# The last pair's projection, residual and LN2 placed inside the MLP rounds of the pair before it

## The diff under test

The four idle score banks become linear banks 3 to 6. The projection of the last pair runs in round 1 of the preceding pair's MLP (one half ahead of fc2, one behind it), the transposes for the residual behind fc2 of round 2, those for LN2 behind fc2 of round 5. ScalarE, VectorE and GpSimd get the matching work at the matching places of their programs: ScalarE's two modulations behind gelu 1 and gelu 6, VectorE's rounding of the LN2 result behind the last fc1, GpSimd's power behind remainder 4. In `back`, the first fc1 of the last pair comes first, and the output transposes of the preceding pair follow it.

```diff
--- before.py
+++ after.py
@@ -904,6 +904,8 @@
         lin = [ps(f"lin{i}") for i in range(3)]
         scb = [ctx.enter_context(nc.psum_tensor(f"t_scb{i}", [P, SIDES, 512], F32)) for i in range(SC)]
         avb = ps("avb")
+        lin += [scb[i][:, s] for i in range(SC) for s in range(SIDES)]
+        LIN = len(lin)
 
         w0_hi = sb("w0_hi", [P, C, 3 * D], F32R)
         w0_lo = sb("w0_lo", [P, C, 3 * D], F32R)
@@ -948,8 +950,8 @@
         g_lo = sb("g_lo", [P, 2, T], F32R)
 
         mr0_full, mr0_free = sem("mr0_full"), sem("mr0_free")
-        full = [sem(f"lin_full{i}") for i in range(3)]
-        free = [sem(f"lin_free{i}") for i in range(3)]
+        full = [sem(f"lin_full{i}") for i in range(LIN)]
+        free = [sem(f"lin_free{i}") for i in range(LIN)]
         mx_full, mx_free, sc_full, exped, av_full, av_free = (
             sem("mx_full"), sem("mx_free"), sem("sc_full"), sem("exped"), sem("av_full"), sem("av_free"))
         w0_in = [sem(f"w0_in{i}") for i in range(C * 3 * D // W_CHUNK)]
@@ -970,14 +972,15 @@
         passed = sem("passed")
 
 
-        nothing = {i: 0 for i in range(3)}
+        nothing = {i: 0 for i in range(LIN)}
         prelude = Banks(uses_of("F"), nothing)
         first_ = Banks(uses_of("FMO"), prelude.after(1))
         second_ = Banks(uses_of("FBMO"), first_.after(1))
         middle_ = Banks(uses_of("XFBMO"), second_.after(1))
         last_ = Banks(uses_of("XBMO"), middle_.after(STEPS - 3))
-        tail_ = Banks(uses_of("XB"), last_.after(1))
-        final_ = Banks(uses_of("X"), tail_.after(1))
+        tail_ = Banks([("proj0", 3), ("proj1", 4), ("xa0", 5), ("xa1", 6), ("ln2_0", 3), ("ln2_1", 4), ("xb0", 5), ("xb1", 6)]
+                      + [x for x in uses_of("B") if x[0][:2] == "fc"], last_.after(1))
+        final_ = Banks([("xb0", 3), ("xb1", 4)], tail_.after(1))
 
         class Kind:
 
@@ -1025,6 +1028,7 @@
         MR_AT = 4
         MR_AFTER = MAXES * (MR_AT + 2)
         RESTS = (4, 6, 8, 10)
+        PROJECT_AT, MID_AT, LN2_AT = 1, 2, 5
 
         def staged(k):
 
@@ -1363,6 +1367,16 @@
                                 next_begins()
                         if front and k == 1 and j == MR_AT:
                             max_rows(kind, t + 1, 0)
+                        if not front and j == PROJECT_AT:
+                            if k == 0:
+                                pe.wait_ge(exped, UNITS * (t + 1))
+                            project(TAIL, t, k)
+                        if not front and j == MID_AT and k == 1:
+                            for i in range(2):
+                                x_mid_back(TAIL, t, i)
+                        if not front and j == LN2_AT and k == 1:
+                            for c in range(C):
+                                ln2(TAIL, t, c)
                     mlp(kind, t - 1, extra)
                 elif front:
                     some(MR_AFTER - MAXES)
@@ -1372,14 +1386,10 @@
 
             def back(t):
                 kind = TAIL
+                fc1(kind, t, 0)
                 for oc in range(C):
-                    project(kind, t, oc)
-                for i in range(2):
-                    x_mid_back(kind, t, i)
+                    LST.read(pe, f"fc2_{oc}")
                 x_out_back(kind, t - 1)
-                for c in range(C):
-                    ln2(kind, t, c)
-                fc1(kind, t, 0)
                 mlp(kind, t, lambda j, k: None)
                 for oc in range(C):
                     kind.read(pe, f"fc2_{oc}")
@@ -1631,11 +1641,12 @@
                 for i in range(2):
                     add_x(kind, f"xa{i}", t, i)
                 norm_stats(xres[:, t % PAIRS], 1, t, st3)
+                normalise(xres[:, t % PAIRS], 1, t, rstd3, xh, xh3_ready)
+                LST.full(dve, f"fc1_{J - 1}")
+                round_h3(kind, t)
                 for i in range(2):
                     add_x(kind, f"xb{i}", t - 1, i)
                 load_m3b(t)
-                normalise(xres[:, t % PAIRS], 1, t, rstd3, xh, xh3_ready)
-                round_h3(kind, t)
                 for i in range(2):
                     add_x(FINAL, f"xb{i}", t, i)
 
@@ -1667,7 +1678,7 @@
                 for c in range(C):
                     modulate(kind, f"ln2_{c}", c, h3, m3a, 2, 3)
 
-            def gelus(kind, n, far, renew=None):
+            def gelus(kind, n, far, renew=None, following=None):
 
                 if far:
                     for i in range(2):
@@ -1683,6 +1694,10 @@
                     if renew is not None:
                         for k in ROUNDED_BESIDE.get(j, ()):
                             round_weights(renew, k)
+                    if following is not None and j == PROJECT_AT:
+                        project(TAIL, following)
+                    if following is not None and j == LN2_AT + 1:
+                        ln2(TAIL, following)
 
             ROUNDED_BESIDE = {3: (0,), 4: (1,), 5: (2,), 6: (3, 4), 7: (5, 6)}
 
@@ -1734,7 +1749,7 @@
                         ln2(kind, t - 1)
                 o_copy(t, 2 * G - 1)
                 if back:
-                    gelus(kind, t - 1, far, renew)
+                    gelus(kind, t - 1, far, renew, None if front else t)
                 if front:
                     exp(t + 1, 0)
                 if back:
@@ -1744,8 +1759,6 @@
 
             def back(t):
                 kind = TAIL
-                project(kind, t)
-                ln2(kind, t)
                 gelus(kind, t, True)
                 fc2_out(kind, t)
 
@@ -1837,11 +1850,14 @@
                     back_gelu(kind, t - 1, range(2))
                 back_o(kind, t)
                 if back:
-                    back_gelu(kind, t - 1, range(2, J), renew)
+                    back_gelu(kind, t - 1, range(2, MID_AT + 3), renew)
+                if not front:
+                    power(1, t, st3, rstd3)
+                if back:
+                    back_gelu(kind, t - 1, range(MID_AT + 3, J), renew)
 
             def back(t):
                 kind = TAIL
-                power(1, t, st3, rstd3)
                 back_ln2(kind, t)
                 back_gelu(kind, t, range(J))
```

## The computation

```python
y = modulate(layernorm(x), cond)                # LN1
q, k, v = split(y @ w_qkv + b_qkv)              # 16 heads of 16
o = softmax(q @ k.T * dh**-0.5) @ v
x = x + gate1(cond) * (o @ w_proj + b_proj)     # projection, residual
z = modulate(layernorm(x), cond)                # LN2
x = x + gate2(cond) * (gelu(z @ w_fc1 + b_fc1) @ w_fc2 + b_fc2)
```

## Baseline

| what | us |
|---|---|
| median of 3 runs | 2039.96 (2038.58 to 2047.83) |
| profiled execution | 2037.34 |
| its span | 2035.6 |
| PE busy in the span | 1853.8 (91%) |
| VectorE busy | 1379.2 (68%) |
| ScalarE busy | 1039.9 (51%) |
| GpSimd busy | 829.4 (41%) |
| mean granted clock of TensorE | 0.953 |

### Profiler output for the unedited kernel

The page is one execution under the profiler, slowest core; times in us unless marked ns, Lnnn a source line. Parts: engine busy times, 40 slices in busy tenths (PEclk is TensorE's granted clock), DMA queues, the critical chain, the costliest instruction groups (busy, mean ns, idle before and its releaser), DMA issues.

```text
span 2035.6 us, 39682 instructions
## 1 busy us (share of the span) xinstructions
PE 1853.8 (91%) x13176; PEld 1358.9 (67%) x13176; DVE 1379.2 (68%) x2522; ACT 1039.9 (51%) x1591; POOL 829.4 (41%) x700
## 2 busy tenths in 40 slices
PE   7988897478999999999999999998999999999996
PEld 6777676356666666667666666666666666666664
DVE  6887887667667666766777666765677667666621
ACT  3555553034555655456545655564556554664463
POOL 2566663322434334433534343443344334333332
PEclk8898999678999999999999999999999999999997
DMA  4200100754235522553355423551465225532600
GB/s 144 78 28 28 56 18 5 124 65 55 30 46 63 63 33 32 79 64 43 76 60 63 55 30 43 64 63 35 48 111 65 31 34 64 63 44 29 107 12 21
DMA packets 100794, 110.62 MB, mean 54 GB/s; under 512 B 13528, under 2 KB 91624, under 8 KB 100456
## 3 DMA queue, kind: packets, MB, share of 16 engines
q1 hardware_dynamic: 100712, 109.55, 36.5%
HBM read 28.09 MB, written 4.24 MB: 16 GB/s over the span
## 4 chain that ended last, share of the span: by engine, by line
PE 54%; DVE 13%; issue 7%; ACT 4%; SPq 1%; DMA 1%; DVEq 1%; POOL 0%; ACTq 0%; POOLq 0%
PE t_lin L1097 7%; PE t_avb L1191 6%; PE t_lin L1101 6%; PE t_lin L1098 6%; DVE t_mx L1494 6%; PE t_scb L1153 5%; PE t_lin L1238 4%; PE t_scb L1180 4%; PE t_lin L1239 3%; PE t_lin L1244 3%; ACT t_prob L1706 2%; PE t_lin L1117 2%; DVE t_h L1462 2%; PE t_lin L1201 1%; PE t_lin L97 1%
## 5 line engine op out<-in xcount | busy, mean ns | idle before, releaser
L1494 DVE TENSOR_REDUCE t_mx<-t_scb 128x4 f32<-128x1024 f32 x384 | 450.9, 1215 | 118.5 <-PE t_scb L1153 118.5
L1706 ACT ACTIVATE t_prob<-t_scb 128x1024 f32<-128x1024 f32 x384 | 377.6, 1036 | 260.5 <-PE t_scb L1180 260.0
L1760 POOL TENSOR_TENSOR t_g_lo<-t_gl,t_g_hi 128x512 fp32r<-128x512 f32 x192 | 247.0, 1286 | 432.4 <-ACT t_gl L1682 432.4
L1681 ACT ACTIVATE t_g_hi<-t_lin,t_bias 128x512 fp32r<-128x512 f32 x192 | 131.9, 687 | 457.5 <-PE t_lin L1101 457.5
L1760 POOL TENSOR_TENSOR t_h_lo<-t_h,t_h_hi 128x512 fp32r<-128x512 f32 x144 | 189.4, 1333 | 383.2 <-DVE t_h_hi L1448 224.6
L1097 PE MATMUL t_lin<-t_h_hi,t_w_hi 128*128 128x512 f32 x576 | 246.3, 428 | 6.8 <-DVE t_h_hi L1453 2.5
L1098 PE MATMUL t_lin<-t_h_hi,t_w_lo 128*128 128x512 f32 x576 | 229.0, 397 | 0.0
L1191 PE MATMUL t_avb<-t_prob,t_vaug 128*32 128x256 f32 x3072 | 206.2, 386 | 1.2 <-ACT t_oe L1710 1.2
L1153 PE MATMUL t_scb<-t_kp,t_qp 49*128 49x256 f32 x1536 | 160.1, 321 | 36.0 <-DVE t_mx L1494 22.2
L1238 PE MATMUL t_lin<-t_g_hi,t_w_hi 128*128 128x512 f32 x384 | 170.7, 445 | 23.1 <-DVE t_h L1462 23.1
L1153 PEld LDWEIGHTS t_scb<-t_kp,t_qp 49*128 49x128 f32 x1536 | 111.1, 195 | 113.9 <-issue 56.6
(11 more groups left out here) (184 smaller groups left out, 3569.3 us busy)
## 6 DMA issues: line engine op xcount, KB each, us to landing
t_qp<-t_qk_hi SPq DMA_DIRECT2D x192, 128.0 KB
t_kp<-t_qk_hi SPq DMA_DIRECT2D x192, 128.0 KB
t_qp<-t_qk_lo SPq DMA_DIRECT2D x96, 128.0 KB
t_kp<-t_qk_lo SPq DMA_DIRECT2D x96, 128.0 KB
g_adj<-in_adj SPq DMA_DIRECT2D x8, 880.0 KB, 4.6
t_prob<-in_tw SPq DMA_DIRECT2D x21, 256.0 KB, 3.6
xres<-in_x SPq DMA_DIRECT2D x8, 512.0 KB, 5.2
out_x<-xres SPq DMA_DIRECT2D x8, 512.0 KB, 3.1
```

The source lines that it names most:

```text
L1494: v.tensor_reduce(mx[:, b, :, p], scb[u % SC][:].rearrange("p s (i k) -> p s i k", i=BT), AX_X, ALU.max).then_inc(mx_free, 1)
L1706: a.activation(prob[:, r:r + SIDES], scb[u % SC][:], ACT.Exp).then_inc(exped, 1)
L1760: g.tensor_tensor(lo, src, hi.bitcast(F32), ALU.subtract).then_inc(done, 1)
```

## Timing with the edit

The edit hardly moved the run time (-0.32%).

The changed kernel takes 2034.57 us, the median of 20 runs (2027.08 to 2042.28); the kernel before, in 20 runs beside it, 2043.09 us (2031.5 to 2049.58). The ratio is 0.9968, 95% interval [0.9955, 0.9982]: 0.32% faster, some 6.5 us, with an interval of 3.7 to 9.2 us. This ratio, like those of the experiments, is not the quotient of the two medians; the medians lie 8.52 us apart, inside that interval too. The time lies inside the range that was given.

What follows compares the result with a forecast made beforehand. Rounds were taken as bound by a TensorE and ScalarE ring, 3.02 us each. Removing 15.7 us of serial work, giving back 8.3 and winning 1.2 by the clock made 8.6 us: 2031.4 us, range 2027 to 2036.5.

Steps and rivals of the forecast that it cites:

- the range that was given: Whole kernel: a time between 2027 and 2036.5 us, given as 8 times in 10.
- What the rounds give back: MLP rounds of the pair before the last: 6.7 us in round 1, 0.8 us per transpose block, together 8.3 us.
- The denser stretch should also keep the clock up: Last MLP: its lowered clock costs up to 1.7 us; 1.2 us was counted as won.
- the sum: Last 80 us: 15.7 us removed, 8.3 us back, 1.2 us won by the clock; 8.6 us, 0.42%.
- The term for round 2: Round 2 of the preceding pair's MLP: a block of eight transposes adds 0.8 us.
- its way to a slower kernel: New holes drop the clock in some 15 rounds, 1.2 us each, 18 us: about 2050 us; chance of slower 0.06.

## Afterwards

### Where the prediction was right, and the step that failed

The forecast was 2031.4 us, 8.6 us less, with 0.60 on a time within 0.5% of before; measured were 2034.57 us and a ratio of 0.9968 [0.9955, 0.9982], which is within 0.5% and clear of 1. Counted from the third fc1 of the preceding pair's MLP, where the work of the two kernels starts to differ, the change takes 7.87 us off.

**The main cause.** What was a serial chain between the last two MLPs, projection, modulation, residual, statistics and LN2 of the last pair, now runs beside the rounds of the MLP before. That stretch shrank from 21.26 to 5.48 us, 15.78 us less (forecast 15.7). That it is mostly the work and not the clock was shown by the kernel before with matmuls put into TensorE's waits there: with the clock at 1.00 throughout, the stretch still took 19.94 us. And it is the part behind the projection that pays: with only the projection moved into the rounds the tail grew from 72.69 to 75.77 us.

**What the rounds give back.** The forecast said 8.3 us, of them 6.7 us in round 1 and 0.8 us for each block of eight transposes. Measured were 9.54 us: 6.59 us in round 1, 2.24 us in round 2, 0.71 us in the rest. Round 1 was read rightly: TensorE works 3.08 us more, waits 1.25 us for GpSimd's remainders, and another 2.26 us because ScalarE, in program order, modulates the second half of the projection before the next gelu. With the modulations put one gelu later round 1 took 7.23 us instead of 9.61 us, and the tail fell to 60.77 us. The Trainium skill, "PSUM — Partial Sum Buffer", section "Engine vs sequencer instructions", says that the queues of ScalarE, VectorE and GpSimd are strictly first in, first out; the trace agrees, the gelu whose input was ready at 1969.85 us started at 1976.48 us, behind both modulations.

**The step that failed** is "The denser stretch should also keep the clock up", taken for the whole tail. It held for the last MLP, which began at full clock and took 22.49 us instead of 23.93 us up to its last product, 1.44 us less (forecast 1.2); the output behind it gave another 0.19 us. It did not hold in the rounds, where the sum put the clock at nothing: TensorE was busy for 6.10 us of round 1's 9.61 us, with two holes of 1.25 and 2.26 us, and the clock fell from 2.4 to 1.2 GHz early in round 2, whose mean was 0.68. The term for round 2 was sized 0.8 us and measured 2.24 us. With ten matmuls that nobody reads in the 2.26 us hole, and nothing else changed, round 2 ran at 1.00 and took 3.69 us instead of 5.26 us; so 1.57 us of it is the clock, and 0.67 us the transposes. That the holes bring the fall rests on four executions: the clock fell in both kernels with the longer hole and in neither of the two where it was filled or gone. The prediction had named such a fall as its way to a slower kernel, but lasting over 15 rounds and 18 us; it lasted part of one. The Trainium skill, "TensorE: Matmul & The Clock Gate", Part 1, says that "the default state is throttled, and activity releases the throttle"; the trace agrees, TensorE had work all through round 2, and the clock, at which a matmul of 512 columns took 0.63 us instead of 0.40 us, was back at 1.00 in round 3.

**The sum.** 15.78 and 1.63 us won, 9.54 us given back, 7.87 us net. The whole executions show 6.5 us by the ratio and 8.52 us by the medians, with an interval from 3.7 to 9.2 us, which holds these and the forecast. That the sum came within 0.73 us is partly luck: round 2 cost 1.44 us more than counted, and the other terms together came out 0.71 us better, 0.43 us of it in the last MLP and its output. The forecast's miss in the absolute time, 3.2 us, is nearly all in the reference: the kernel before, at 2039.96 us in the three runs that the forecast started from, had a median of 2043.09 us in twenty.

### What to carry to other kernels

A serial chain at the end of a kernel can be hidden in the rounds before it if idle buffers allow it, but price each inserted piece on every engine in program order: the projection's modulations, which ScalarE had to finish ahead of a gelu, kept TensorE waiting for 2.26 us in a ring that waits for the gelu, while LN2's modulations and transposes, placed in later rounds, are within the 0.71 us that all the rounds from the third on lost. Where the piece is inserted matters as much as that it is: the projection's modulations one gelu later were worth another 4.05 us of the tail here, 2.38 us of it in round 1 and 1.67 us in round 2. When single executions spread by more than the effect, compare traces from a common point just ahead of the change, not by their spans.

### What the runs showed of the hardware

The clock fell inside an MLP that otherwise keeps TensorE busy. Both kernels whose round 1 had holes of about 1.25 and 2.26 us showed it in round 2 (mean 0.68 and 0.62); neither of the two in which the longer hole was filled or gone did (1.00). Four executions are few, and how often it would fall was not tried.

The same part of the program got another clock in another execution. The 29 us that end 0.18 us ahead of the third fc1, the last attention step and the first rounds, which the change does not touch, ran at 1.00 in the profile before and at 0.94 after and with the hole filled (view of windows, in this order):

```profile
1933.73:1962.73 29.00, 24.85 (x253) 15.89 (x251) 13.38 (x36) 22.70 (x35) 4.86 (x4) 1.00 0.05 21
1939.00:1968.00 29.00, 24.85 (x235) 15.84 (x227) 13.38 (x36) 21.99 (x35) 4.85 (x4) 0.94 0.06 21
1937.04:1966.04 29.00, 24.84 (x235) 15.83 (x227) 13.38 (x36) 22.03 (x35) 4.85 (x4) 0.94 0.06 21
```

GpSimd's first power in the transformer blocks stood at 357.30 us before and 361.34 us after (timeline, before and after):

```profile
357.30 1.01 POOL L1764 TENSOR_TENSOR t_rstd<-t_var,t_mhalf 128x4 f32<-128x4 f32 x1 [2.99 <-DVE t_var L1404]
```

```profile
361.34 1.01 POOL L1777 TENSOR_TENSOR t_rstd<-t_var,t_mhalf 128x4 f32<-128x4 f32 x1 [2.99 <-DVE t_var L1414]
```

So 4.04 of the 5.27 us by which the profiled execution after was late had arisen by then, in the graph layer and the first instructions behind it, whose code is the same in both.
